# Self-attention with value products by high and low parts, one step later, and a spread-out weight merge

## The edit

The values `v` are split into `v_hi` and `v_lo`, and the difference of the previous and the own block, `dv`, into `dv_hi` and `dv_lo`. The own product now takes the unmasked transposed probabilities, in `pT_hi` (ScalarE) and `pT_lo` (VectorE); the previous block's takes the masked parts with `dv`. Two float32 matmuls a step (one in a tile with one block) become six fp32r matmuls (three). The output product of a step moves one `c` later, and with it the add and the store of `x1`. Heads 12 to 15 are merged one in each `c` from -3 to 0, head 15 in the bank `ps_a`. The sum of absolute feed-forward weights moves from VectorE to ScalarE. In cross-attention, VectorE makes `p_lo` of the last unit but one and half of the last.

```diff
-        v = sb("v", [P, TPB, P])
+        v = work[:, 1024:1408].rearrange("p (s n) -> p s n", s=3)
+        v_hi = sb("v_hi", [P, 2, P], F32R)      # and v_lo, dv_hi, dv_lo
+        pT_hi = sb("pT_hi", [P, G1 * P], F32R)  # and pT_lo, pT_prev_hi, pT_prev_lo
-        CS = range(-9, STEPS + 3)
+        CS = range(-9, STEPS + 4)
-            return range(4) if c == -8 else range(2 * (c + 9), 2 * (c + 9) + 2) if -8 < c < -1 else []
+            return range(4) if c == -8 else range(2 * (c + 9), 2 * (c + 9) + 2) if -8 < c < -3 else range(c + 15, c + 16) if -3 <= c <= 0 else []
...
# scalar, after the exponentials of step c
+                if 0 <= c - 1 < STEPS:
+                    k = c - 1
+                    act.wait_ge(pT_made, k + 1)
+                    if k:
+                        act.wait_ge(a_made, k)
+                    if len(blocks(k // 4)) == 2:
+                        act.wait_ge(pT_prev_hi_ready, two_blocks(k + 1))
+                    act.activation(pT_hi[:, :], ps_pT[:, :], ACT.Copy).then_inc(pT_hi_ready, 1)
+                t = tile_of(c, 1)
+                if t is not None:
+                    act.activation(v_hi[:, t % 2, :], v[:, t % 3, :], ACT.Copy).then_inc(v_hi_ready, 1)
+                if 0 <= c < FFN_CHUNKS:
+                    act.wait_ge(f_abs_in[c % 4], 16 * (c // 4 + 1))
+                    act.activation(f_abs[:, c % 4, :], f_abs[:, c % 4, :], ACT.Abs, accum_out=f_part[:, c:c + 1]).then_inc(f_part_ready, 1)
...
# vector
-                    dve.tensor_tensor(out=pT_own, in0=ps_pT, in1=own_part, op=ALU.mult)
-                    dve.tensor_tensor(out=pT_prev, in0=ps_pT, in1=prev_part, op=ALU.mult)      # two blocks
+                    dve.tensor_tensor(out=pT_prev_hi, in0=ps_pT, in1=prev_part, op=ALU.mult)   # two blocks
-                        dve.tensor_reduce(out=f_part[:, c:c + 1], in_=f_abs[:, c % 4, :], axis=AXX, op=ALU.add,
-                                          apply_absolute_value=True).then_inc(f_part_ready, 1)
...
+                # last in the step, after the reciprocal
+                    dve.wait_ge(pT_hi_ready, k + 1)
+                    dve.tensor_tensor(out=pT_lo, in0=ps_pT, in1=pT_hi, op=ALU.subtract)
+                    dve.tensor_tensor(out=pT_prev_lo, in0=pT_lo, in1=prev_part, op=ALU.mult)   # two blocks
...
# gpsimd, once a tile
+                        pool.tensor_tensor(out=dv[:, :], in0=v[:, (t - 1) % 3, :], in1=v[:, t % 3, :], op=ALU.subtract)
+                    pool.tensor_tensor(out=v_lo[:, t % 2, :], in0=v[:, t % 3, :], in1=v_hi[:, t % 2, :], op=ALU.subtract)
+                    pool.tensor_tensor(out=dv_lo[:, t % 2, :], in0=dv[:, :], in1=dv_hi[:, t % 2, :], op=ALU.subtract)
...
# tensor
-                    last = pe.matmul(ps_a[:, :], v[:, blk[-1], :], pT_own[:, :], start=True, stop=len(blk) == 1)
+                    last = three(ps_a[:, :], v_hi[:, t % 2, :], v_lo[:, t % 2, :], pT_hi[:, :], pT_lo[:, :], True, len(blk) == 1)
                     if len(blk) == 2:
-                        last = pe.matmul(ps_a[:, :], v[:, blk[0], :], pT_prev[:, :], start=False, stop=True)
+                        last = three(ps_a[:, :], dv_hi[:, t % 2, :], dv_lo[:, t % 2, :], pT_prev_hi[:, :], pT_prev_lo[:, :], False, True)
...
-                if 0 <= c - 2 < STEPS:      # output product
-                    k = c - 2
+                if 0 <= c - 3 < STEPS:
+                    k = c - 3
...
# cross-attention: vector
+                if c == HEADS - 1 and r >= 2:
+                    blocks = slice(r - 2, 2)
+                    dve.wait_ge(hi_ready, v + 1)
+                    dve.wait_ge(pv_done, v - 2)
+                    dve.tensor_tensor(out=p_lo[:, v % 3, blocks], in0=p[:, v % 3, blocks], in1=p_hi[:, r, blocks].bitcast(F32), op=ALU.subtract)\
+                        .then_inc(last_lo_ready, 1)
```

More of the change, by code:

```diff
@@ L172, in phase_self_attention @@
         own_place = window[:, 0:P].bitcast(U32).unsqueeze(1).to_broadcast([P, G1, P])
-        own_part = window[:, 2 * P:3 * P].unsqueeze(1).to_broadcast([P, G1, P])
         prev_part = window[:, 3 * P:4 * P].unsqueeze(1).to_broadcast([P, G1, P])
         x1 = rows[:, 0:2, :]
+        v = work[:, 1024:1408].rearrange("p (s n) -> p s n", s=3)
+        dv = work[:, 1408:1536]
+        q_t = work[:, 1536:2048].rearrange("p (j a n) -> p j a n", j=G1, a=2)
         q_sq = work[:, 2048:2560].rearrange("p (j n) -> p j n", j=G1)
@@ L194, in phase_self_attention @@
         kT_lo = sb("kT_lo", [P, TPB * P], F32R)
-        v = sb("v", [P, TPB, P])
+        v_hi = sb("v_hi", [P, 2, P], F32R)
+        v_lo = sb("v_lo", [P, 2, P], F32R)
+        dv_hi = sb("dv_hi", [P, 2, P], F32R)
+        dv_lo = sb("dv_lo", [P, 2, P], F32R)
         q = sb("q", [P, 2, G1, P])
-        q_t = sb("q_t", [P, G1, 2, ROT])
         q_ss = sb("q_ss", [P, 2, G1])
@@ L209, in phase_self_attention @@
         inv_den = sb("inv_den", [P, 2, G1])
-        pT_own = sb("pT_own", [P, G1 * P])
-        pT_prev = sb("pT_prev", [P, G1 * P])
+        pT_hi = sb("pT_hi", [P, G1 * P], F32R)
+        pT_lo = sb("pT_lo", [P, G1 * P], F32R)
+        pT_prev_hi = sb("pT_prev_hi", [P, G1 * P], F32R)
+        pT_prev_lo = sb("pT_prev_lo", [P, G1 * P], F32R)
         aT_hi = sb("aT_hi", [P, 2, G1 * P], F32R)
@@ L245, in phase_self_attention @@
             sem(n) for n in ("sink_arg_ready", "sink_exp_ready", "exp_ready", "den_ready", "inv_ready", "p_ready"))
-        placed, pT_made, pT_own_ready, pT_prev_ready = (sem(n) for n in ("placed", "pT_made", "pT_own_ready", "pT_prev_ready"))
+        placed, pT_made, pT_hi_ready, pT_lo_ready, pT_prev_hi_ready, pT_prev_lo_ready = (
+            sem(n) for n in ("placed", "pT_made", "pT_hi_ready", "pT_lo_ready", "pT_prev_hi_ready", "pT_prev_lo_ready"))
+        v_hi_ready, v_lo_ready, dv_ready, dv_hi_ready, dv_lo_ready = (
+            sem(n) for n in ("v_hi_ready", "v_lo_ready", "dv_ready", "dv_hi_ready", "dv_lo_ready"))
         a_made, aT_hi_ready, aT_lo_ready = sem("a_made"), sem("aT_hi_ready"), sem("aT_lo_ready")
@@ L266, in two_blocks, with two_block_tiles @@
             return SPB // 4 * 3 * (k // SPB) + max(0, k % SPB - GROUPS)
+        def two_block_tiles(t):
+            return t - (t + TPB - 1) // TPB
         def tile_of(c, ahead):
@@ L272, in merged_heads @@
         def merged_heads(c):
-            return range(4) if c == -8 else range(2 * (c + 9), 2 * (c + 9) + 2) if -8 < c < -1 else []
+            return range(4) if c == -8 else range(2 * (c + 9), 2 * (c + 9) + 2) if -8 < c < -3 else range(c + 15, c + 16) if -3 <= c <= 0 else []
         def merge_bank(m):
+            if m == H1 - 1:
+                return ps_a[:, :]
             return (ps_s[:, 0:2, :].rearrange("p a n -> p (a n)"), ps_s[:, 2:4, :].rearrange("p a n -> p (a n)"), ps_pT[:, :], ps_qT[:, :])[m % 4]
@@ L331, in load_abs @@
                 if k == 0:
+                    sp.wait_ge(w12_made, 3 * G1)
+                if k == 2:
                     sp.wait_ge(w12_made, H1)
@@ L355, in _ @@
             load_abs(1)
-            for c in range(STEPS + 3):
+            for c in range(STEPS + 4):
                 if c + 2 < FFN_CHUNKS:
@@ L374, in _ @@
                     fetch.late(sp, x1_rows)
-                if c % 4 == 2 and 0 <= (c - 6) // 4 < TILES:
-                    t = (c - 6) // 4
+                if c % 4 == 3 and 0 <= (c - 7) // 4 < TILES:
+                    t = (c - 7) // 4
                     sp.wait_ge(x1_ready, t + 1)
@@ L413, in _ @@
                     act.activation(qck[:, :], ps_front[:, 0:2 * P], ACT.Copy).then_inc(qck_ready, 1)
-                    if t >= 4:
-                        act.wait_ge(a_made, 4 * (t - 2))
-                    act.activation(v[:, t % TPB, :], ps_front[:, 2 * P:3 * P], ACT.Copy).then_inc(v_ready, 1)
+                    if t >= 3:
+                        act.wait_ge(v_lo_ready, t - 2)
+                        act.wait_ge(dv_ready, two_block_tiles(t - 1))
+                    act.activation(v[:, t % 3, :], ps_front[:, 2 * P:3 * P], ACT.Copy).then_inc(v_ready, 1)
                     act.wait_ge(qck_ready, t + 1)
@@ L457, in _ @@
                     act.activation(sink_exp[:, c % 2, :], sink_arg[:, c % 2, :], ACT.Exp).then_inc(sink_exp_ready, 1)
+                if 0 <= c - 1 < STEPS:
[8 more added lines that the diff above has]
+                if t is not None:
+                    act.wait_ge(v_ready, t + 1)
+                    if t >= 2:
+                        act.wait_ge(a_made, 4 * (t - 1))
+                    act.activation(v_hi[:, t % 2, :], v[:, t % 3, :], ACT.Copy).then_inc(v_hi_ready, 1)
+                t = tile_of(c, 0)
+                if t is not None and t % TPB:
+                    act.wait_ge(dv_ready, two_block_tiles(t + 1))
+                    act.activation(dv_hi[:, t % 2, :], dv[:, :], ACT.Copy).then_inc(dv_hi_ready, 1)
+                if 0 <= c < FFN_CHUNKS:
+                    act.wait_ge(f_abs_in[c % 4], 16 * (c // 4 + 1))
```

(81 more changed lines are left out.)

## The program it belongs to

```python
q = rmsnorm(rope(h @ wq_comp @ wq_up)) * q_norm_w      # 16 heads of 128
k = rmsnorm(rope(h @ wk)) * k_norm_w                   # one head of 128
v = h @ wv                                             # one head of 128
mask = (diff >= 0) & (diff < 128)                      # diff = query row - key row
probs = softmax(concat([where(mask, q k^T / sqrt(128), -1e30), sink], -1))
attn = probs[..., :t] @ v
x = x + einsum("btgi,gio->btgo", attn by 4 groups of heads, out_w1) @ out_w2
```

## Baseline

| what | value |
|---|---|
| median of 3 runs | 1629.74 us (1628.8 to 1629.92) |
| the profiled execution, its own time | 1629.57 us |
| the profiled execution, span | 1627.7 us |
| PE busy in the span | 1550.6 us (95%) |
| VectorE (DVE) busy | 1225.9 us (75%) |
| ScalarE (ACT) busy | 1185.9 us (73%) |
| GpSimd (POOL) busy | 1270.6 us (78%) |
| first and last value product of self-attention start at | 89.4 us, 595.4 us |
| last group of PE, cross-attention's `p_lo` product, starts at | 1307.51 us |

### Its profile

The page is one execution under the profiler, slowest core; times in us unless marked ns, Lnnn a source line. Parts: engine busy times, 40 slices in busy tenths (PEclk is TensorE's granted clock), DMA queues, the critical chain, the costliest instruction groups (busy, mean ns, idle before and its releaser), DMA issues. The chain is left out here.

```text
span 1627.7 us, 23944 instructions
## 1 busy us (share of the span) xinstructions
PE 1550.6 (95%) x7520; PEld 1070.9 (66%) x7520; DVE 1225.9 (75%) x2240; ACT 1185.9 (73%) x1962; POOL 1270.6 (78%) x1142
## 2 busy tenths in 40 slices
PE   8899999999999987999999999999999979999996
PEld 3478777787787755666667666766656536666664
DVE  2489989878877756788887888778888666777773
ACT  2355456777755434999899899989998937878875
POOL 0387787787777723999999999999999959988850
PEclk9999999999999998999999999999999999999999
DMA  7214241333331004310412033001201230010000
GB/s 252 101 65 98 74 93 49 111 119 115 115 105 40 33 19 116 99 46 14 121 39 59 21 88 85 24 29 43 76 10 56 110 123 1 33 34 27 27 15 26
DMA packets 57190, 110.24 MB, mean 68 GB/s; under 512 B 9244, under 2 KB 13596, under 8 KB 56682
## 3 DMA queue, kind: packets, MB, share of 16 engines
q1 hardware_dynamic: 55488, 107.64, 21.7%
q10 hardware_dynamic: 1578, 1.07, 0.2%
HBM read 71.26 MB, written 18.88 MB: 55 GB/s over the span
## 5 line engine op out<-in xcount | busy, mean ns | idle before, releaser
L1427 POOL TENSOR_TENSOR x_p_lo<-x_p,x_p_hi 128x1024 fp32r<-128x1024 f32 x256 | 606.1, 2395 | 58.8 <-ACT x_p_hi L1201 32.8
L1337 DVE TENSOR_REDUCE x_maxes<-x_ps_a 128x1 f32<-128x1024 f32 x252 | 306.9, 1218 | 114.4 <-PE x_ps_a L1527 111.4
L1164 ACT ACTIVATE x_p<-x_ps_b,x_any_valid 128x1024 f32<-128x1024 f32 x256 | 284.9, 1113 | 54.6 <-PE x_ps_b L1507 48.9
L1201 ACT ACTIVATE x_p_hi<-x_p 128x1024 fp32r<-128x1024 f32 x256 | 271.2, 1059 | 6.3
L1507 PE MATMUL x_ps_b<-x_Q,x_K 103*128 103x512 f32 x512 | 218.7, 508 | 12.0 <-ACT x_p L1164 10.3
L1561 PE MATMUL x_ps_o<-x_p_hi,x_V 128*96 128x512 f32 x512 | 208.6, 407 | 4.5 <-POOL x_p_lo L1427 4.4
L1562 PE MATMUL x_ps_o<-x_p_lo,x_V 128*96 128x512 f32 x512 | 201.4, 393 | 0.0
L1527 PE MATMUL x_ps_a<-x_K,x_Q 99*128 99x512 f32 x504 | 165.2, 409 | 4.7 <-POOL x_Q L1416 2.8
L443 ACT ACTIVATE a_aT_hi<-a_ps_a 128x512 fp32r<-128x512 f32 x64 | 38.3, 598 | 174.2 <-PE a_ps_a L726 141.0
L1507 PEld LDWEIGHTS x_ps_b<-x_Q,x_K 103*128 103x128 f32 x512 | 87.5, 190 | 106.0 <-issue 58.3
L454 ACT ACTIVATE a_work<-a_ps_s,a_neg_max,a_q_r 128x128 f32<-128x128 f32 x256 | 113.9, 465 | 5.3 <-DVE a_neg_max L549 5.2
(11 more groups left out here) (286 smaller groups left out, 4001.2 us busy)
## 6 DMA issues: line engine op xcount, KB each, us to landing
shared<-in_L_ffn_w_gate SPq DMA_DIRECT2D x16, 512.0 KB, 4.2
shared<-in_L_ffn_w_up SPq DMA_DIRECT2D x16, 512.0 KB, 4.1
shared<-in_L_ffn_w_down SPq DMA_DIRECT2D x16, 512.0 KB, 4.2
shared<-in_ctx SPq DMA_DIRECT2D x8, 1024.0 KB, 7.8
x_scratch<-rows SPq DMA_DIRECT2D x31, 256.0 KB, 2.0
x_Q<-x_q_hi SPq DMA_DIRECT2D x112, 64.0 KB, 2.0
shared<-in_L_attn_out_w SPq DMA_DIRECT2D x6, 1024.0 KB, 8.1
ffn_quant<-shared SPq DMA_DIRECT2D x24, 256.0 KB, 4.5
```

The lines of the kernel that those rows point to most:

```text
L1164: act.activation(p[:, v % 3, :, :], ps_b[:, :, :], ACT.Exp, scale=any_valid[:, b % 2:b % 2 + 1]).then_inc(exp_ready, 1)
L1201: act.activation(p_hi[:, r], p[:, v % 3], ACT.Copy).then_inc(hi_ready, 1)
L1337: dve.tensor_reduce(out=maxes[:, c % 2, 3 + r:4 + r], in_=scores_bank(n)[:, :, :], axis=mybir.AxisListType.XY, op=ALU.max).then_inc(max_re ...
L1427: pool.tensor_tensor(out=p_lo[:, v % 3], in0=p[:, v % 3], in1=p_hi[:, r].bitcast(F32), op=ALU.subtract).then_inc(lo_ready, 1)
```

## Forecast, written ahead of the run

The prediction took PE to bound the kernel in self-attention. Gains of 18, 3, 1 and 2.5 us less 4 us of stalls made about 20 us, so 1609 us, from 1602 to 1620.

## On the chip

About level: a run takes 0.44% less time than it did.

The changed kernel takes 1622.76 us (median of 7 runs, 1620.2 to 1625.71) against 1629.78 us before (7 runs): ratio 0.9956, 95% interval 0.9947 to 0.9966. That is 7 us less, where 20 were forecast, and above the forecast range of 1602 to 1620 us. The profiled execution took 1622.15 us, its span is 1620.3 us.

A forecast was written before the change was run, and what follows sets the result against it.

The forecast's parts named there:

- PE bounds the kernel: Self-attention: PE is busy 30.00 of 30 us and 99.55 of 100, other engines have slack, so PE's cost is the kernel's.
- Six fp32r matmuls: Self-attention value products: 0.32 us saved in each of 48 two-block steps, 0.16 in 16 others, about 18 us.
- stalls of about 4 us: Self-attention two-block steps: VectorE's extra 128x512 operation, about 0.6 us, brings the last low part late; PE loses about 4 us.
- The spread merge: Start of self-attention: merging one head a step starts the first steps earlier and fills PE gaps, 3 us gained.
- The later output product: End of self-attention: it fills a wait of about 1 us, once.
- The last low part of cross-attention: End of cross-attention: VectorE takes one and a half of POOL's last four low parts; the last comes about 2.5 us sooner.
- The strongest way named for the other side: Two-block steps: the chain scores to masked low part stalls PE 0.6 us each, 29 us lost, about 1634 us; slower 0.03.

## Looking back

### Why the prediction was wrong on the size, and what the runs showed

The forecast was 1609 us, from 1602 to 1620; measured were 1622.76, which is 7 us under the kernel before in place of 20. The direction was right, but not for the reason given: the value products, which were to bring nearly all of the gain, brought a loss, and smaller terms that were sized too low carried the result. That is luck.

Most of what follows is read in one stretch of self-attention, the 59 steps from the first score product of step 4 to that of step 63: 476.5 us before (103.8 to 580.3) and 476.7 after (96.6 to 573.3). In the profiled executions the account is: 7.2 us gained ahead of it; in it 5.9 gained by the rest of the change and 6.1 lost by the split; 0.3 lost from there to the last output product; 3.7 gained from the last output product to the feed-forward; 3.0 lost in the feed-forward.

**The main cause.** The split value products do not bring 18 us less 4; they cost about 8. With them alone put back to float32 matmuls and the rest of the change kept, the kernel took 1614.2 us. Splitting takes work off PE and puts it on the three engines that prepare its operands. Against that kernel with the float32 matmuls, ScalarE was busy for 350.1 us in the 59 steps in place of 310.2, VectorE for 415.9 in place of 375.4 and GpSimd for 404.5 in place of 370.6. These three pass small results to each other in order, the sink's argument, its exponential, the sum, the reciprocal, then the high and low parts. In the step from 130 to 135 us that chain can be followed from wait to wait to PE's value product, which comes last; that it is this chain in every step is read from the totals of the waits and was not tried link by link. Without the low-value matmuls, 26 us of PE's work, the kernel took 1620.3 us against its 1622.8: PE was no longer the limit. Without GpSimd's three operations a tile on the values it took 1613.6 us, without VectorE's masked low part 1611.3, with the absolute sum on ScalarE cut to 8 columns 1616.7, and with the first two cuts together 1603.3. Work taken off GpSimd alone and off ScalarE alone gave time back. So did the masked low part, but it acts on two queues, as GpSimd's powers beside it shrank with it, and VectorE's share was not told apart. The first two together gave 20 us for 10 and 11 alone, so they nearly add up, as links of one chain would.

**"PE bounds the kernel, so what a step costs on PE is what it costs the kernel."** True of the kernel before: PE was busy 473.2 of 476.5 us. It does not hold across a change that also loads the others. This is the step that failed. The trace of before had a warning: GpSimd was busy 369.7 us of the 476.5 and waited another 94.5 within the sink chain (61.2 for the reciprocal, 33.3 for the sum's operands), so its gaps lay inside the chain. After the change it was busy 404.5 and waited 58.5. The gaps took in part of the new work and not all of it: 15.7 us of it taken away shortened the 59 steps by 10.6.

**"Six fp32r matmuls take 1.40 us in place of 1.72, about 18 us in all."** The price was right, the gain did not come. Without the masked low part and GpSimd's operations on the values the six matmuls took 1.42 us on average, and the 59 steps 457.0 us, against 470.6 with float32 products; that is 13.6 us where these steps were to give 16.6 (45 two-block ones by 0.32 and 14 others by 0.16). In the changed kernel itself the six took 1.63 us on average, from 1.38 to 1.98. In one of these steps the three on the previous block started 0.38 us behind the third (305.65 to 306.03 us) and not 0.23, as the masked low part was ready only then.

**"VectorE gets one more operation of 0.6 us; stalls of about 4 us."** The risk named was the right one, and its size was off: the split cost the 59 steps 6.1 us where its matmuls were to save 16.6, so the delays came to about 23 us. The operation reads both inputs from SBUF and took a median of 0.92 us, up to 1.06; the one that had no GpSimd instruction beside it took 0.69. GpSimd's power, which ran beside it in 45 of the 64 steps, took 1.46 us in the median in place of 1.02, 19 us in all. GpSimd's new operations on the values, 16 us, and ScalarE's 60 us (about 40 for the parts, 20 for the absolute sum) were in no term of the sum. That VectorE stood at 94% before with PE full was taken as proof of room; its busy share told nothing of where the low parts stand in its queue, behind a reciprocal that waits for GpSimd. The Trainium skill, "SBUF — State Buffer", section "Who interferes with whom", states that a VectorE instruction with two SBUF inputs contends with a GpSimd instruction that reads SBUF; the powers at 1.46 us beside the masked low part and 1.02 without it agree.

**"The spread merge brings 3 us at the start."** It brought more: step 4 started 7.2 us earlier (103.8 to 96.6 us). Step 0 itself starts 2.75 us earlier, and from 80 to 100 us the granted clock was 0.95 in place of 0.84, by an estimate from these two worth some 2 us (0.11 of 20). The remainder was not traced. The size is not steady: six variants of the changed kernel, with the same spread merge, reached step 4 at 96.0 to 100.1 us, at a granted clock of 0.83 to 1.00 from 80 to 100 us, so the start gave between 3.7 and 7.8 us.

**"The later output product fills 1 us, once."** Undersized. With float32 products kept, the 59 steps took 470.6 us against 476.5. Before, PE waited 2.9 us in them and its weight loads 10.6 for the low part of the attention output (`aT_lo`); in that kernel both waits are gone. The absolute sum had moved to ScalarE as well, and the two were not tried apart. But the sum runs in steps 0 to 23 only, and of the 5.9 us, 5.2 fall behind the start of step 24 (from there to step 63 it took 313.8 us before and 308.7 with the float32 products kept). This points to the later output product for most of it, in the steps and not once at the end.

**"The last low part of cross-attention comes 2.5 us sooner."** The part is seen: from the start of the closing output products to the first gate product of the feed-forward it took 35.0 us before (1282.3 to 1317.3) and 33.3 after (1273.6 to 1306.9), 1.7 less. The whole way from the last output product of self-attention to the feed-forward is 3.7 us shorter than before, and 3.2 to 4.8 shorter in six variants of the changed kernel that differ from it in self-attention alone; the rest of it was not traced. But in the first 30 us of the feed-forward the granted clock was 0.89 and not 1.00, and the feed-forward took 3.0 us longer. This is no fixed price of the change: in the six variants, with the same feed-forward, it took 310.0 to 312.9 us, against 310.4 before and 313.4 after.

The strongest way named for the other side was the right mechanism in kind: the chain from the scores to the masked low part as the period of the steps. It was priced at 29 us against 24.5 gained and given small odds. What it came to is about 23 us in the 59 steps: the 16.6 that the matmuls were to save, and 6.1 beyond, measured against the kernel with float32 value products. The kernel came out faster all the same because the start, the later output product and the end of cross-attention brought more than was counted for them.

### What to carry to other kernels

When a matmul is split into cheaper ones, count first the operations that make the parts, on each engine, in the stage where they run, and set each beside that engine's busy time plus its waits inside its own chain, not its busy time alone. A quick test for the limit is to drop part of the bottleneck engine's work and nothing else: if 26 us of matmuls bring 2, further savings there are worth nothing until the low parts come sooner. The kernel also leaves something untried: PE waits for a low part ahead of all three matmuls that share it, although the first of each three reads only high parts, so the order of the six could hide some of the wait.

PE's busy share did not show its limit: it was 98% in the 59 steps (466.3 of 476.7 us), and the same 2633 matmuls were busy for 454.6 us once the masked low part and GpSimd's operations on the values were left out. The Trainium skill, "Perfetto Trace Analysis", section "Identifying the Most-Contended Engine", states that the busy share of matmuls is not a good measure of how close TensorE is to its peak, because pipelined instructions look smaller in the trace. That holds here, but the error is on the other side: the share read too high.

### What the runs showed of the hardware

VectorE's 128x1024 subtraction with both inputs in SBUF took 3.78 us while GpSimd made its own low parts at 2.36 us each beside it; the 128x512 one with GpSimd's in its way only at its start took 0.80. The long one started at 1290.57 us, GpSimd's two ended at 1293.28, and it ended 1.07 us behind them. That looks like waiting rather than sharing: the Trainium skill, "SBUF — State Buffer", section "Who interferes with whom", states that the port pair which the two engines share is an exclusive lock, and that issue order decides who blocks. The waiting agrees. The order is not seen in the starts: VectorE's record starts 0.32 us ahead of GpSimd's second (1290.57 and 1290.89), and yet that one kept its usual 2.38 us. In the self-attention steps both sides were longer: 0.91 to 1.06 us for a masked low part beside a power, 0.69 for the one with nothing of GpSimd's beside it; 1.46 to 1.48 us for the 45 powers that overlap a masked low part, 1.01 to 1.29 for the 19 others.

The first fp32r matmul behind a recorded wait of PE stood 0.31 to 0.34 us ahead of the next in the value products of steps 4 to 59 of the changed kernel (13 cases), where 0.23 is the rule; in some places it did so without a recorded wait.

The start of the feed-forward ran at a lower granted clock after the change, in the two profiled executions compared here. The first 30 us of it, before and then after, with its first 5 us alone after:

```profile
1317.00:1347.00 30.00, 22.13 (x104) 9.15 (x104) 20.98 (x51) 15.77 (x24) 18.40 (x16) 1.00 0.34 133
```

```profile
1307.00:1312.00 5.00, 5.00 (x16) 1.80 (x14) 1.85 (x8) 2.07 (x5) 0.56 (x1) 0.66 0.98 319
...
1307.00:1337.00 30.00, 23.98 (x98) 9.38 (x97) 18.61 (x46) 13.71 (x22) 16.07 (x15) 0.89 0.35 131
```

A granted clock of 0.66 over the first 5 us means that part of them ran at 1.2 GHz and not at 2.4; by an estimate from 0.11 of 30 us it is worth about 3 us, more than the 1.7 us that the end of cross-attention had gained. In six variants of the changed kernel that differ from it in self-attention alone, the clock of the first 5 us was 1.00 in four, 0.73 in one and 0.66 in one. What makes it fall stays open.
